# Five table buffers and three id buffers in a DLRM tower, with the last tile's gram in two halves around tile 2's pair products

### What is the reference?

```python
import jax.numpy as jnp

def reference(dense, ids, tables, W_top1, b_top1, W_top2, b_top2, W_top3):
    # 26 tables with rows of 128 floats (11 of them have 1000 rows, 6 have 1250), batch 512
    e = jnp.stack([tables[f][ids[:, f]] for f in range(26)], axis=1)
    combined = jnp.concatenate([dense[:, None, :], e], axis=1)          # 512 x 27 x 128
    gram = jnp.einsum('bfd,bgd->bfg', combined, combined)
    iu, ju = jnp.triu_indices(27, k=1)
    h = jnp.concatenate([dense, gram[:, iu, ju], dense], axis=1)        # 512 x 607
    h = jnp.maximum(h @ W_top1 + b_top1, 0.0)                           # 607 x 512
    h = jnp.maximum(h @ W_top2 + b_top2, 0.0)                           # 512 x 256
    return h @ W_top3                                                   # 256 x 1
```

### Which lines change?

The raw table buffers go from three to five, as one tensor, and the id buffers from two to three. The copied grams, layer one's results and the output row now lie in the raw buffers (ScalarE's first gram copy waits for the last low part), and layer two's results in the buffer of ScalarE's distances. TensorE transposes the last quartet of tile 3 ahead of tile 2's pair products, makes the first half of tile 3's gram ahead of them and the second half behind them; layer three of tile 2 moves behind the last tile's pair products. VectorE makes both halves of layer two's relu for tiles 0 to 2, where ScalarE made one. The last tile's block moves are shared out anew among SyncE, ScalarE and GpSimd. In the order in which VectorE makes low parts and one-hots nothing changes.

```diff
@@ -27,8 +27,8 @@
 MEDIUM_CHUNKS = 10
 SMALL_ROWS = 1000
 MEDIUM_ROWS = 1250
-RAW = 3
-WANTED = 2
+RAW = 5
+WANTED = 3
 DVE_RING = 6
 ACT_RING = 2
 
...
@@ -123,7 +123,8 @@
         def sem(name):
             return ctx.enter_context(nc.semaphore(name))
 
-        table = [sb(f"table{i}", [P, MEDIUM_CHUNKS, D]) for i in range(RAW)]
+        tables_sb = sb("tables_sb", [P, RAW * MEDIUM_CHUNKS, D])
+        table = [tables_sb[:, i * MEDIUM_CHUNKS:(i + 1) * MEDIUM_CHUNKS, :] for i in range(RAW)]
         parts = [max(len(groups[g]) * chunks(g) for g in range(i, GROUPS, 2)) for i in range(2)]
         table_hi = [sb(f"table_hi{i}", [P, parts[i], D], F32R) for i in range(2)]
         table_lo = [sb(f"table_lo{i}", [P, parts[i], D], F32R) for i in range(2)]
...
@@ -142,7 +143,6 @@
         identity = sb("identity", [P, P])
         dense_sb = sb("dense_sb", [P, B])
         feat = sb("feat", [P, B, PITCH])
-        gram = sb("gram", [P, NF, P])
         pairs = sb("pairs", [P, KC, B])
         w_pairs_sb = sb("w_pairs_sb", [KP, KC, H1])
         w_dense_sb = sb("w_dense_sb", [P, 2, H1])
...
@@ -152,12 +152,13 @@
         b2_sb = columns_sb[:, N1:N1 + N2]
         w3_sb = columns_sb[:, N1 + N2:N1 + 2 * N2]
 
-        def tower(buffer, first, n):
-            return table[buffer][:].rearrange("p c d -> p (c d)")[:, first:first + n * P].rearrange("p (n s) -> p n s", s=P)
-
-        h1 = [tower(t // 2, (t % 2) * N1 * P, N1) for t in range(TILES)]
-        h2 = [tower(0, 2 * N1 * P, N2), tower(1, 2 * N1 * P, N2), tower(2, 0, N2), tower(2, N2 * P, N2)]
-        y_row = table[2][:].rearrange("p c d -> p (c d)")[0:1, 2 * N2 * P:2 * N2 * P + B]
+        def tower(first, n):
+            return tables_sb[:, first:first + n, :]
+
+        gram = tower(0, NF)
+        h1 = [tower(NF + t * N1, N1) for t in range(TILES)]
+        y_row = tower(NF + TILES * N1, TILES)[0:1].rearrange("p n s -> p (n s)")
+        h2 = [distance[:].rearrange("p a s -> p (a s)")[:, t * H2:(t + 1) * H2].rearrange("p (n s) -> p n s", s=P) for t in range(TILES)]
 
         transposed_ps = [psum(f"transposed_ps{i}", [P, T_PER_BANK, P]) for i in range(T_BANKS)]
         gram_ps = [psum(f"gram_ps{k}", [P, 512]) for k in range(BLOCKS)]
...
@@ -220,7 +221,7 @@
         layer2_done = [sem(f"layer2_done{n}") for n in range(2)]
         h1_made_act = sem("h1_made_act")
         h1_made_dve = sem("h1_made_dve")
-        h2_made = [sem("h2_made_act"), sem("h2_made_dve")]
+        h2_made = [sem(f"h2_made{n}") for n in range(2)]
         layer3_done = sem("layer3_done")
         y_copied = sem("y_copied")
         out_written = sem("out_written")
...
@@ -304,7 +305,7 @@
 
                 sp.wait_ge(gram_copied_act, BLOCKS * (t + 1))
                 sp.wait_ge(gram_copied_dve, BLOCKS * (t + 1))
-                for b in (1, 4, 2, 3, 0, 5, 6, 7) if t < LAST else (1, 2, 0):
+                for b in (1, 4, 2, 3, 0, 5, 6, 7) if t < LAST else (1, 4, 0):
                     move_block(sp, t, b)
             sp.wait_ge(y_copied, 2)
             sp.dma_start(out, y_row).then_inc(out_written, 16)
...
@@ -332,7 +333,7 @@
 
             pool.wait_ge(gram_copied_act, BLOCKS * TILES)
             pool.wait_ge(gram_copied_dve, BLOCKS * TILES)
-            for b in (6, 7):
+            for b in (5, 6, 7):
                 move_block(pool, LAST, b, small_blocks_moved)
 
         @block.tensor
...
@@ -444,8 +445,8 @@
                     pe.wait_ge(h1_made_act, NH * m)
                     pe.wait_ge(h1_made_dve, NH * m)
                 if m == LAST and c == KC - 1:
-                    pe.wait_ge(pairs_moved[m][c], 16 * (len(CHUNK_BLOCKS[c]) - 2))
-                    pe.wait_ge(small_blocks_moved, 32)
+                    pe.wait_ge(pairs_moved[m][c], 16)
+                    pe.wait_ge(small_blocks_moved, 48)
                 else:
                     pe.wait_ge(pairs_moved[m][c], 16 * len(CHUNK_BLOCKS[c]))
                 for n in range(N1):
...
@@ -555,20 +556,22 @@
             layer2(1)
             layer1_dense(2)
             transpose_quartet(3, 2)
+            transpose_quartet(3, 3)
+
+
+            for i in range(PIECES):
+                gram_piece(3, 0, i)
             for c in range(KC):
                 layer1_pairs(2, c)
-            transpose_quartet(3, 3)
-
-
-            for k in range(BLOCKS):
-                for i in range(PIECES):
-                    gram_piece(3, k, i)
+            for i in range(PIECES):
+                gram_piece(3, 1, i)
             layer2(2)
             layer1_dense(LAST)
-            for m in range(LAST):
-                layer3(m)
+            layer3(0)
+            layer3(1)
             for c in range(KC):
                 layer1_pairs(LAST, c)
+            layer3(2)
             layer2(LAST)
             layer3(LAST)
 
...
@@ -632,9 +635,10 @@
                     dve.tensor_scalar(h1[m][:, n, :], h1_products(m, n), b1_sb[:, n:n + 1], 0.0,
                                       ALU.add, ALU.max).then_inc(h1_made_dve, 1)
 
-            def relu2(m):
-                dve.wait_ge(layer2_done[1], m + 1)
-                dve.tensor_scalar(h2[m][:, 1, :], h2_products(1), b2_sb[:, 1:2], 0.0, ALU.add, ALU.max).then_inc(h2_made[1], 1)
+            def relu2(m, products):
+                for n in products:
+                    dve.wait_ge(layer2_done[n], m + 1)
+                    dve.tensor_scalar(h2[m][:, n, :], h2_products(n), b2_sb[:, n:n + 1], 0.0, ALU.add, ALU.max).then_inc(h2_made[n], 1)
 
             dve.wait_ge(row_numbers_made, 2)
             half = SMALL_CHUNKS // 2
...
@@ -666,20 +670,20 @@
             relu1(0)
             evacuate(2, 3)
             copy_gram(2, 0)
-            relu2(0)
+            relu2(0, range(N2))
             copy_gram(2, 1)
             evacuate(3, 0)
             relu1(1)
             evacuate(3, 1)
-            relu2(1)
+            relu2(1, range(N2))
             evacuate(3, 2)
-            relu1(2)
             evacuate(3, 3)
             copy_gram(3, 0)
+            relu1(2)
             copy_gram(3, 1)
-            relu2(2)
+            relu2(2, range(N2))
             relu1(LAST)
-            relu2(LAST)
+            relu2(LAST, [1])
 
         @block.scalar
         def _(act):
...
@@ -801,6 +805,7 @@
             make_onehot(9)
             evacuate(1, 2)
             act.wait_ge(weights_loaded, 16 * N_WEIGHT_DMAS)
+            act.wait_ge(lo_made, low_count_of_table(NP - 1))
             copy_gram(0, 0)
             evacuate(1, 3)
             copy_picked(8)
...
@@ -810,21 +815,18 @@
             copy_gram(1, 1)
             relu1(0)
             copy_gram(2, 0)
-            relu2(0)
             copy_gram(2, 1)
             relu1(1)
-            relu2(1)
+            copy_gram(3, 0)
             relu1(2)
-            copy_gram(3, 0)
             copy_gram(3, 1)
 
             act.wait_ge(gram_copied_act, BLOCKS * TILES)
             act.wait_ge(gram_copied_dve, BLOCKS * TILES)
-            for b in (4, 3, 5):
+            for b in (2, 3):
                 move_block(nc.scalar, LAST, b)
-            relu2(2)
+            relu1(LAST)
             copy_y(0, 2)
-            relu1(LAST)
             relu2(LAST)
             copy_y(LAST, LAST)
 
```

### What did one profiled run look like?

How to read it: one execution, slowest core, us unless ns; L and a number is a source line. 1 busy time by engine, 2 the same in 40 slices (tenths; PEclk the granted TensorE clock), 3 DMA queues, 4 the chain that set the end, 5 groups by cost and what they waited for, 6 DMA issues and landing times.

```text
span 114.2 us, 3605 instructions
## 1 busy us (share of the span) xinstructions
PE 100.0 (88%) x1560; PEld 86.4 (76%) x1560; DVE 67.8 (59%) x133; ACT 55.9 (49%) x85; POOL 68.4 (60%) x66
## 2 busy tenths in 40 slices
PE   4999996999999998299999996978999976379992
PEld 4976774888878798299898984966999965378890
DVE  0399999997999994997366245530555303441021
ACT  5386798994996836966256033220432111330221
POOL 3479899778777777887777777777675000004000
PEclk9999999999999999999999999999999999985999
DMA  2993899968448689971222242232223100002000
GB/s 60 296 406 115 330 344 346 318 220 237 172 133 322 234 251 357 383 216 46 52 52 63 66 108 50 65 89 82 52 57 86 44 8 0 6 0 52 22 0 1
DMA packets 7939, 16.38 MB, mean 144 GB/s; under 512 B 1913, under 2 KB 3955, under 8 KB 7924
## 3 DMA queue, kind: packets, MB, share of 16 engines
q1 hardware_dynamic: 5786, 12.17, 30.1%
q0 software_dynamic: 1856, 3.68, 12.5%
q10 hardware_dynamic: 282, 0.32, 1.1%
HBM read 15.37 MB, written 0.00 MB: 135 GB/s over the span
## 4 chain that ended last, share of the span: by engine, by line
PE 39%; POOL 27%; DMA 10%; issue 9%; DVE 5%; SPq 5%; another core or an unknown queue 2%; ACT 1%
POOL rows L329 27%; PE gram_ps L413 11%; PE picked_ps L347 9%; DMA rows<-tbl,ids_sb 6%; PE picked_ps L469 6%; SPq L260 5%; PE picked_ps L452 5%; DMA ids_sb<-ids 3%; PE transposed_ps L397 2%; DVE gram L625 2%; PE transposed_ps L481 2%; PE picked_ps L426 2%; DMA pairs<-gram 2%; PE gram_ps L452 1%
## 5 line engine op out<-in xcount | busy, mean ns | idle before, releaser
L329 POOL DMA_INDIRECT rows<-tbl,ids_sb x56 | 66.3, 1184 | 19.5 <-issue 16.8
L347 PE MATMUL picked_ps<-onehot_dve,table_hi 128*128 128x512 f32 (+1 forms) x114 | 37.1, 350 | 1.2 <-DVE onehot_dve L586 1.0
L347 PE MATMUL picked_ps<-onehot_dve,table_lo 128*128 128x512 f32 (+1 forms) x114 | 35.6, 339 | 0.0
L586 DVE TENSOR_SCALAR onehot_dve<-wanted,row_small 128x512 fp32r<-128x512 int32 (+1 forms) x63 | 30.8, 546 | 6.4 <-DMA wanted<-pick_ids 4.6
L347 PEld LDWEIGHTS picked_ps<-onehot_dve,table_hi 128*128 128x128 f32 x114 | 21.6, 190 | 5.1 <-issue 2.1
L347 PEld LDWEIGHTS picked_ps<-onehot_dve,table_lo 128*128 128x128 f32 x114 | 21.4, 188 | 2.6 <-DVE table_lo L591 0.3
L413 PE MATMUL gram_ps<-feat 128*27 128x27 f32 x1024 | 15.2, 193 | 5.2 <-issue 3.0
L413 PEld LDWEIGHTS gram_ps<-feat 128*27 128x27 f32 x1024 | 12.3, 104 | 8.5 <-issue 4.5
L625 DVE COPY gram<-gram_ps 27x432 f32<-27x432 f32 x16 | 9.7, 607 | 14.2 <-PE gram_ps L413 14.0
L740 ACT COPY gram<-gram_ps 27x432 f32<-27x432 f32 x16 | 8.2, 509 | 18.3 <-PE gram_ps L413 18.1
L591 DVE TENSOR_TENSOR table_lo<-table,table_hi 128x512 fp32r<-128x512 f32 (+1 forms) x24 | 15.6, 699 | 1.5 <-ACT table_hi L691 1.5
(11 more groups left out here) (42 smaller groups left out, 73.0 us busy)
## 6 DMA issues: line engine op xcount, KB each, us to landing
table<-pick_tables SPq DMA_DIRECT2D x10, 512.0 KB, 5.4
wanted<-pick_ids SPq DMA_DIRECT2D x4, 512.0 KB, 5.2
rows<-tbl,ids_sb POOLq DMA_INDIRECT x56, 4.2
wanted<-pick_ids SPq DMA_DIRECT2D x3, 256.0 KB, 5.0
w_pairs_sb<-w_pairs SPq DMA_DIRECT2D x1, 768.0 KB
table<-pick_tables SPq DMA_DIRECT2D x1, 640.0 KB, 6.9
table<-pick_tables SPq DMA_DIRECT2D x2, 256.0 KB, 4.1
w_dense_sb<-w_dense SPq DMA_DIRECT2D x1, 512.0 KB
```

What stands on the lines that cost most here:

```text
L329: pool.indirect_dma_start(rows[t % (TILES - 1)][:, f, :], None, tables[f], bass.IndirectOffsetOnAxis(ap=ids_sb[:, t * NG + f:t * NG + f + ...
L347: last = nc.tensor.matmul(picked_ps[p % 2][:, a, 0:width], part[g % 2][:, a * n + c, :], onehot[:, a, 0:width], start=c == 0 and part is t ...
L586: dve.tensor_scalar(onehot_dve[m % DVE_RING][:, 0:n, 0:width], wanted[i][:, 0:n, samples], row_numbers(g)[:, c:c + 1], None, ALU.is_equal) ...
```

### What were the times without the change?

| What | Before |
|---|---|
| Median of 3 runs (lowest to highest) | 115.59 us (115.32 to 116.0) |
| Profiled execution: time, span | 115.96 us, 114.2 us |
| TensorE busy, matmuls | 100.0 us, 88% of the span |
| VectorE, ScalarE, GpSimd busy | 67.8, 55.9, 68.4 us |
| The 56 gathers on GpSimd | 66.3 us, mean 1184 ns |
| Chain that ended last | PE 39%, POOL 27%, DMA 10%, issue 9% |
| Mean granted clock of TensorE | 0.985 |

### What did the forecast say?

TensorE, busy 88% of the span, was taken to bound most of the kernel. About 1 us from table-pass gaps was cancelled by later gathers; tail 2.5 us, clock 0.5, less 0.4, net 2.6: 113.0 us, range 111.0 to 115.3.

### What happened to the run time?

New time over old: 0.968, so faster.

| What | Before | After |
|---|---|---|
| Median, first measurement (4 executions each) | 115.72 us (115.32 to 116.0) | 111.99 us (111.31 to 112.7) |
| Ratio, 95% interval | | 0.968 [0.960, 0.977] |
| Median, second measurement (18 and 13 executions on one chip) | 114.81 us (111.33 to 118.06) | 111.41 us (110.23 to 114.11) |
| Profiled execution: time, span | 115.96 us, 114.2 us | 112.58 us, 110.8 us |

In the second measurement executions of one kernel lie up to 6% apart, so medians stand here with their extremes; a ratio of the quickest executions alone is 0.993 [0.985, 1.001] there, but it rests on 2 of the 18 of before, and six more executions of the kernel before come out 2% slower than those 2.

A forecast was written before the change was run, and what follows sets the result against it.

The forecast's parts named there:

- some clock: Tail, where the granted clock had dropped to 0.8 and 0.5: perhaps 0.5 us gained.
- the tail: Pair products' wait of 0.74 us and gram stall of 2.47 us: 3.2 us, of which about 2.5 counted.
- the table passes: Two TensorE gaps, 1.0 us for a one-hot and 2.6 us for gathered rows; gain there offset by later gathers.
- both gaps: TensorE's waits in the table passes, 1.0 us for a late one-hot and 2.6 us for rows; about 1 us counted.
- the later end of the gathers: GpSimd: earlier loads press on early gathers, one or two more slow; takes back the about 1 us from the gaps.
- The first gap: Table passes: TensorE waits 1.0 us for a one-hot VectorE made late for lack of ids; more buffers should close it.
- a covered wait: Tail: tile 2's pair products wait 0.74 us for moved blocks; the first gram half ahead of them covers it.
- a shorter stall in the last gram: Tile 3's gram stalls 2.47 us, taken for an instruction underrun; the break between the halves should shorten it.
- lose 0.4 us: Tail: layer three of tile 2, now behind the last pair products, gives back about 0.4 us.

### Why the time was foretold and its reasons were not

The time lay where the prediction had it, 111.99 us in a range of 111.0 to 115.3 around 113.0, but that was in good part luck: the sum behind it put the gain in the wrong place, 2.5 us and some clock in the tail and nothing, on balance, in the table passes. Measured in traces it is about 1.65 us in the table passes and 0.9 us in the tail, which happens to add up to the 2.6 us of the forecast.

The main cause, and the largest part that the traces show, is the earlier loading of tables and ids. With three table buffers and two id buffers, the load of a table waits for a low part of the table three places ahead, and it lands too late. In the run that kept the changed kernel and only held its loads back as with three table buffers and two id buffers, ScalarE waited 0.90 us for a table, VectorE 1.02 us for ScalarE, and TensorE 0.87 us for VectorE. In all six traces with the old loads ScalarE waits for tables near 17, 36 and 44 us, and in none of the four with the early ones. How much is lost differs between executions: TensorE reached tile 1's third quartet of transposes at 50.50 to 50.76 us in four traces with the early loads, and at 51.45 to 53.62 us in six with the old ones, 50.6 and 52.2 us in the mean. That is 1.65 us of the gain (1.4 us without the trace in which the granted clock fell on the way), and 2.45 us in the pair of traces measured first. The times point the same way but can't show it alone: in one session the early loads alone (old tail in the changed kernel) took 113.05 us, the new tail alone (loads held back as before) 113.71 us, both, with later weights, 112.36 us, and the kernel before 114.35 us, with executions of each 2.7 to 5.3 us apart.

**The step that failed first: "I count only about 1 us from both gaps, and I let the later end of the gathers take that back."** The prediction expected the heavier early loads to slow one or two gathers, so that the gathers end later, and charged TensorE for it. The gathers did end later, at 84.00 to 86.48 us in the four traces with the early loads against 81.16 to 83.09 us in five of the six with the old ones, about 3 us in the mean. The charge is what failed: TensorE waited for rows in none of the four, so the later end cost nothing, and what the earlier tables gave was kept. The first trace of before hides this. Three slow gathers (4.37, 3.67 and 2.80 us) let it end at 87.38 us, later than the 86.48 us after; they were that execution's, for the same three take 0.94, 1.25 and 1.19 us in a second trace of the same kernel. They had made the rows late, and so the wait of 2.6 us in that trace, which hid a smaller one behind it, that for the late table. No other trace has a wait for rows.

**The first gap was misread.** The prediction said that VectorE made the one-hot near 20 us late because its ids had not come. The wait of 4.6 us that VectorE had for its ids was the one at the very start. Near 20 us VectorE was busy with four low parts in a row (16.83 to 19.33 us after the change), which stand in front of the one-hots in its program, and TensorE's wait is 1.05 us after the change, as it was 1.04 us before. That much the earlier loads could not take. In the other five traces with the old loads it was 1.33 to 1.83 us, and in all four with the early ones 1.04 to 1.05 us, so late tables add to it there too.

**The tail was mis-sized.** It was to give 2.5 us from a covered wait (tile 2's pair products waited for their moved blocks) and a shorter stall in the last gram, with 0.5 us of clock on top, and to lose 0.4 us. The wait of 0.74 us did go. The stall in the gram shrank by 0.69 us, from 2.47 to 1.78 us, where nearly all of it had been counted; in the other traces it is 2.19 to 2.47 us with 256 small matmuls in a row, and 1.78 to 2.06 us with the pair products between the halves. It sits ahead of the last four matmuls of the gram in each. In this pair of traces the clock gave nothing back: the granted clock fell to half behind the stall after the change too, from 98 to 100 us, and the second layer took 3.57 us against 2.76. Layer three of tile 2 cost 0.6 us (from the last pair product to the last layer three 2.75 us, against 2.14), not 0.4. From the third quartet to the last layer three the traces with the new tail take 58.6 us in the mean, and those with the old one 59.5: 0.9 us, with ranges that overlap (57.66 to 59.75 and 58.03 to 61.07). The clock blurs it: the trace at 58.03 is the only one that kept the full clock in that part, and between the traces in which it fell once there, 57.7 us stands against 59.0.

**The weights were not the reason.** They move with the tables in the queue. With the weights of the kernel before held until 47.14 us the waits for one-hots stayed (1.83 and 1.06 us) and the time did not fall (116.33 us against 115.68); with the weights of the changed kernel held until 37.45 us no wait came back.

What stays open: the means of the traces add up to 1.65 + 0.9 = 2.6 us, and the medians differ by 3.4 and 3.7 us. Part of the rest may be clock: over all executions whose clock is on record, 15 of 26 with the early loads ran at 1.00 throughout, and 10 of 62 with the old ones. Why is not shown. A move of the awaited quartet out of the way in the kernel before gave 0.8 us, with a spread of 4 us, too wide to say how often an execution loses the full 2.5 us. Nor was it tried whether the table buffers or the id buffers count, nor was the stall in the gram taken away.

### What carries over to other kernels?

When a chain of helpers (load, high part, low part, one-hots) feeds the bottleneck engine, look at what the first helper waits for, not only at the bottleneck's own wait: a buffer more in front can take out a wait that another one hides. One trace shows one execution; a wait that hangs on when GpSimd gets its work done should be looked for in a second trace before it carries a sum. And a stall called "issue" shouldn't be counted as gained because its surroundings change; here a little over a quarter of it went. Last, a helper that gets slower costs nothing until somebody waits for it: here GpSimd's gathers ended some 3 us later and TensorE waited for none of them.

### What did the runs show of the hardware?

GpSimd's gathers varied from execution to execution of one program: between 8.63 and 20.08 us three of them start in the first trace of before, and seven in the second. These three ran, in the first trace, while VectorE had no idle time:

```profile
8.63 4.37 POOL L329 DMA_INDIRECT rows<-tbl,ids_sb  x1 [0.31 <-issue]
13.30 3.67 POOL L329 DMA_INDIRECT rows<-tbl,ids_sb  x1 [0.30 <-issue]
17.28 2.80 POOL L329 DMA_INDIRECT rows<-tbl,ids_sb  x1 [0.30 <-issue]
```

```profile
10.02 2.86 DVE L586 TENSOR_SCALAR onehot_dve<-wanted,row_small 128x512 fp32r<-128x512 int32 x7
12.79 1.29 DVE L591 TENSOR_TENSOR table_lo<-table,table_hi 128x512 fp32r<-128x512 f32 x2
13.99 2.86 DVE L586 TENSOR_SCALAR onehot_dve<-wanted,row_small 128x512 fp32r<-128x512 int32 x7
16.76 2.50 DVE L591 TENSOR_TENSOR table_lo<-table,table_hi 128x512 fp32r<-128x512 f32 x4
19.16 4.74 DVE L586 TENSOR_SCALAR onehot_dve<-wanted,row_small 128x1024 fp32r<-128x1024 int32 x7
```

Two of them end 0.12 us after a run of seven one-hots does (13.00 against 12.88 us, and 16.97 against 16.85), the third, at 20.08 us, in the middle of one. The Trainium skill's page "SBUF — State Buffer", section "SBUF: two separate sides", says that VectorE and GpSimd share a pair of ports which some VectorE operations hold as an exclusive lock, with the other engine blocked meanwhile. The first two ends fit that picture and the third doesn't, no run here isolates it, and other gathers beside the same VectorE work took 1.2 us.

The stall ahead of the gram's last four matmuls was at the same place in both orders, and the same TensorE instructions stand ahead of it in both. In each of the ten traces a packet of 16 KiB on the instruction queue starts shortly before it, 0.15 to 0.17 us with 256 small matmuls in a row and 0.55 to 0.66 us with the pair products between the halves, and TensorE goes on 2.3 to 2.6 us after that start, in both orders. By these times the stall got shorter mostly by the packet's earlier start. The Trainium skill's page "Runtime: NRT & Kernel Launch", section "Instruction fetch mechanics", says that an engine's instructions are refilled in blocks of 16 KiB, each fetched while the block before it runs. The page of the profile agrees with the block's size: 12 packets and 0.20 MB on the instruction queue. That the stall is such a fetch fits all ten traces; no run took the fetch away, so it is not shown.

The granted clock fell to 0.50, the lower of its two levels, behind this stall in eight of the ten traces. In the other two it didn't, though TensorE had stood still for 2.19 and 2.47 us.
